# Two groups of tokens, products without bias rows, and one more step between a block's products

**Trace summary.** The page is one execution under the profiler, slowest core; times in us unless marked ns, Lnnn a source line. Parts: engine busy times, 40 slices in busy tenths (PEclk is TensorE's granted clock), DMA queues, the critical chain, the costliest instruction groups (busy, mean ns, idle before and its releaser), DMA issues.

```text
span 875.3 us, 18111 instructions
## 1 busy us (share of the span) xinstructions
PE 692.1 (79%) x4912; PEld 616.1 (70%) x4912; DVE 561.6 (64%) x2118; ACT 325.1 (37%) x797; POOL 463.8 (53%) x703
## 2 busy tenths in 40 slices
PE   3668999698999999977549699999999999990000
PEld 3556878487877778756549699999999999990000
DVE  2744575567686867574456457777777777764655
ACT  1206351344444444332114235555555555550000
POOL 7784999271726363636577303666666666661000
PEclk8959997779898989887759889999999999995555
DMA  5300000342424341313355534555555555545785
GB/s 166 105 3 19 19 1 1 130 144 83 153 91 148 104 152 46 119 48 112 104 180 176 173 107 130 160 160 166 157 165 160 160 159 160 160 123 200 243 253 187
DMA packets 69970, 112.15 MB, mean 128 GB/s; under 512 B 12028, under 2 KB 53826, under 8 KB 69602
## 3 DMA queue, kind: packets, MB, share of 16 engines
q1 hardware_dynamic: 47538, 66.52, 25.5%
q0 software_dynamic: 16768, 40.72, 13.4%
q10 hardware_dynamic: 5568, 3.76, 1.4%
HBM read 61.84 MB, written 51.62 MB: 130 GB/s over the span
## 4 chain that ended last, share of the span: by engine, by line
PE 62%; DVE 11%; POOL 9%; DMA 8%; SPq 4%; issue 3%; ACT 3%; POOLq 0%; DVEq 0%; ACTq 0%
PE bank L1347 12%; DMA yt<-ytok 5%; PE bank L1571 4%; PE bank L1572 3%; PE bank L1573 3%; PE bank L1574 3%; PE bank L1575 3%; PE bank L1576 3%; PE bank L1594 2%; PE bank L1593 2%; PE bank L1595 2%; PE bank L1407 2%; PE bank L1592 2%; PE bank L1389 2%; PE bank L1485 2%
## 5 line engine op out<-in xcount | busy, mean ns | idle before, releaser
L781 POOL DMA_INDIRECT ytok<-ysb,yidx x168 | 161.1, 959 | 142.9 <-DVE yidx L1311 113.1
L761 POOL DMA_INDIRECT xs<-rowbuf,slot_i x160 | 156.0, 975 | 71.3 <-issue 47.1
L1283 DVE TENSOR_TENSOR hl_l<-bank,hl_h 128x512 fp32r<-128x512 f32 x104 | 71.8, 691 | 6.7
L1294 DVE TENSOR_TENSOR a_l<-bank,a_h 128x256 fp32r<-128x256 f32 x104 | 44.1, 424 | 43.9 <-ACT a_h L792 43.5
L1288 DVE TENSOR_TENSOR act_t<-bank,glu 128x256 f32<-128x256 f32 x104 | 44.1, 424 | 43.2 <-ACT glu L921 43.0
L1347 PE MATMUL bank<-ident,xr 128*128 128x128 f32 x416 | 63.9, 278 | 9.7 <-DMA xr<-xd 9.7
L921 ACT ACTIVATE glu<-bank 128x256 f32<-128x256 f32 x104 | 39.9, 384 | 77.2 <-PE bank L1576 71.7
L792 ACT CAST a_h<-bank 128x256 fp32r<-128x256 f32 x104 | 38.8, 373 | 75.2 <-PE bank L1347 75.2
L792 ACT CAST hl_h<-bank 128x512 fp32r<-128x512 f32 x104 | 61.7, 594 | 8.1 <-PE bank L1347 8.1
L1572 PE MATMUL bank<-wx,hl_h 128*128 (+1 forms) x208 | 61.8, 297 | 0.0
L1573 PE MATMUL bank<-wx,hl_l 128*128 (+1 forms) x208 | 58.5, 281 | 0.0
(11 more groups left out here) (391 smaller groups left out, 2057.8 us busy)
## 6 DMA issues: line engine op xcount, KB each, us to landing
xr<-xs SPq DMA_DIRECT2D x168, 144.0 KB
yt<-ytok SPq DMA_DIRECT2D x32, 384.0 KB
xd<-rowbuf SPq DMA_DIRECT2D x8, 640.0 KB, 3.5
xr<-xd SPq DMA_DIRECT2D x20, 256.0 KB
patch_sb<-in_patches_dram SPq DMA_DIRECT2D x8, 384.0 KB
out_dram<-ot ACTq DMA_DIRECT2D x32, 96.0 KB
ytok<-ysb,yidx POOLq DMA_INDIRECT x168
xs<-rowbuf,slot_i POOLq DMA_INDIRECT x160, 2.5
```

The source lines that it names most:

```text
L761: pool.indirect_dma_start(out=xs[turn // GT], in_=rowbuf[turn % 2][:, t, :], in_offset=None, out_offset=bass.IndirectOffsetOnAxis(ap=slot_ ...
L781: pool.indirect_dma_start(out=ytok, in_=ysb[:, n % SLOTS_Y, j, :], in_offset=None, out_offset=bass.IndirectOffsetOnAxis(ap=yidx[:, n % SLO ...
```

**Starting point.**

| what | before |
|---|---|
| time, median of 3 runs | 874.53 us (873.0 to 876.1) |
| the profiled execution's own time | 877.09 us |
| its span in the profile | 875.3 us |
| TensorE busy | 692.1 us (79%) |
| VectorE busy | 561.6 us (64%) |
| ScalarE busy | 325.1 us (37%) |
| GpSimd busy | 463.8 us (53%) |
| mean granted TensorE clock | 0.859 |
| share of TensorE in the chain that ended last | 62% |

**Task.**

```python
h = concat([tok(x), txt(x_txt)], axis=1)
h = h + attn(layernorm(h))
xt = layernorm(h)
scores = softmax(xt @ gate_w + gate_b)
# 4 of 8 groups of two experts, then 4 of the 16 experts
w_full[t, idx] = scores[t, idx] * 2.5
up = silu(einsum('td,edh->teh', xt, Wu) + bu)
gt = einsum('td,edh->teh', xt, Wg) + bg
act = up * gt * w_full[:, :, None]
y = einsum('teh,ehd->td', act, Wd) + w_full @ bd
y = y + (silu(xt @ sWu + sbu) * (xt @ sWg + sbg)) @ sWd + sbd
return h + y
```

**Patch.** There are now two groups of four turns, each with its own sorted table, filler rows and 46 pairs, with 10 shared pairs ahead of them: 112 pairs in all. The 20 tiles of the first group are loaded, added and stored among the pairs of the second, one to a pair. The two products that only added the bias of the up and gate weights are gone: two rows of ones below the 64 rows of the low part meet two rows of bias (high and low part) in a copy of the weights, `wb2`. The down bias of all experts is added in the shared pairs, by a product of the turned routing weights (`wkeep`, `wt`) with the bias, and in no expert pair. The low product waits on its own, the split of the low part is two instructions, and the down products of a pair come two pairs after its first products. The 16 transfers of filler rows go out four to a pair. The copy of the 64 columns in the routing rows moves from GpSimd to ScalarE.

```diff
@@ -56,7 +56,7 @@
 NTRIG = NQ * 10
 
 
-GROUPS = 1
+GROUPS = 2
 GT = TURNS // GROUPS
 TPG = GT * TILES
 TOPK = 4
...
@@ -609,21 +612,21 @@
                     sp.dma_start(xd[turn * TILES * P:(turn + 1) * TILES * P, :].rearrange("(t p) c -> p t c", p=P),
                                  rowbuf[turn % 2][:, :, 0:WCOL]).then_inc(S[f"xd_out{turn}"], 16)
 
-            def init_rows(g):
-
-
-                sp.wait_ge(S["table_ready"], 3 * (g + 1))
-                for e0 in range(0, E, 4):
-                    _, rows = nc.values_load_multi_w_load_instructions(starts[g][0:1, e0:e0 + 4], engines=[ENG.SP],
-                                                                       min_val=0, max_val=DUMMY - P)
-                    for r in rows:
-                        sp.dma_start(xs[g][bass.ds(r, P), :], init_in[g, 0]).then_inc(S[f"init_out{g}"], 16)
+            def init_rows(g, e0):
+                sp.wait_ge(S["table_ready"], 2 * (g + 1))
+                _, rows = nc.values_load_multi_w_load_instructions(starts[g][0:1, e0:e0 + 4], engines=[ENG.SP],
+                                                                   min_val=0, max_val=DUMMY - P)
+                for r in rows:
+                    sp.dma_start(xs[g][bass.ds(r, P), :], init_in[g, 0]).then_inc(S[f"init_out{g}"], 16)
 
             def route(s, turn):
-                if s == 7 and turn == GT - 1 and GROUPS > 1:
-                    init_rows(0)
+                return
 
             def weights(i):
+                if i == 0:
+                    sp.wait_ge(S["bug_ready"], 1)
+                    for k in range(2):
+                        sp.dma_start(bugd[k], bug[k * SLOT:k * SLOT + ES, :].bitcast(F32)).then_inc(S["bug_out"], 16)
                 if i + STAGES < len(staged):
                     load_stage(i + STAGES)
 
...
@@ -635,6 +638,9 @@
                         load_stage(i)
 
             run(sp, image, attend, route, weights)
+
+            def low_weights(e0, e1, name):
+                load(wb2[0:DB, e0:e1, :].bitcast(F32), wx[0:DB, e0:e1, WB:WB + 2 * HID].bitcast(F32), name)
 
             def load_pair(q):
                 kind, g, i = SEQUENCE[q]
...
@@ -643,6 +649,9 @@
                     sp.wait_ge(S["aout_done"], TILES * TURNS)
                     sp.wait_ge(S["x2n_act"], 3 * TURNS)
                     sp.wait_ge(S["x2n_dve"], 2 * TURNS)
+                    sp.wait_ge(S["bug_out"], 32)
+                    load(wb2[DB:DB + 2, :, :].bitcast(F32), bugd, "wb_in")
+                    low_weights(E, ES, "wb_in")
                 if m >= 0:
                     sp.wait_ge(S["y0_ready"], m + 1)
                     sp.wait_ge(S["y1_ready"], m + 1)
...
@@ -655,9 +664,9 @@
                     sp.dma_start(dst[:, :, 0:WCOL], xd[t0:t0 + 2 * P, :].rearrange("(j p) c -> p j c", p=P)).then_inc(S[f"xr_in{q % SLOTS_X}"], 16)
                     return
                 if i == 0:
-                    sp.wait_ge(S["table_ready"], 3 * (g + 1))
-                    sp.wait_ge(S[f"scattered{2 * g}"], 16 * TPG * TOPK // 2)
-                    sp.wait_ge(S[f"scattered{2 * g + 1}"], 16 * TPG * TOPK // 2)
+                    sp.wait_ge(S["table_ready"], 2 * (g + 1))
+                    for k in range(2):
+                        sp.wait_ge(S[f"scattered{2 * g + k}"], 16 * TPG * TOPK // 2)
                     sp.wait_ge(S[f"init_out{g}"], 16 * (1 + E))
                 _, regs = nc.values_load_multi_w_load_instructions(table[g][i:i + 1, 0:4], engines=[ENG.SP],
                                                                    min_val=0, max_val=DUMMY)
...
@@ -682,9 +691,12 @@
                         sp.dma_start(dst[rows], src[rows]).then_inc(S[f"yt_in{k % SLOTS_T}"], 16)
 
             for q in range(NPAIR):
-                if q == INIT_ROWS:
-                    init_rows(GROUPS - 1)
+                kind, g, i = SEQUENCE[q]
+                if kind == "shared" and 0 <= i - INIT_ROWS < 4:
+                    init_rows(g, 4 * (i - INIT_ROWS))
                 load_pair(q)
+                if q == 3:
+                    low_weights(0, E, "wb_experts_in")
                 k = q - FIRST_SUM
                 if 0 <= k < EARLY_SUMS:
                     load_tile(k)
...
@@ -885,6 +893,10 @@
                         act.wait_ge(S[f"xd_out{turn - 2}"], 16)
                     normalize([rowbuf[turn % 2][:, t, 0:D] for t in range(TILES)],
                               [h2[:, tile_of(turn, t), :] for t in range(TILES)], ln[1], range(3), "x2n_act")
+                    act.wait_ge(S["x2n_act"], 3 * (turn + 1))
+                    act.wait_ge(S["x2n_dve"], 2 * (turn + 1))
+                    buf = rowbuf[turn % 2]
+                    copy(buf[:, :, P + DB:WCOL], buf[:, :, P:P + DB], "dup_ready")
 
             def route(s, turn):
                 if s == 0:
...
@@ -924,6 +935,8 @@
             def act_high(q):
                 act.wait_ge(S["at_done"], q + 1)
                 at(act, "dn_done", 2 * (q - 1))
+                if SEQUENCE[q][0] == "shared":
+                    copy(wt[:, q % 2, :], AT_[q % 2][0:ES, 2 * P:4 * P], "wt_ready")
                 copy(a_h[:, q % 2, :], AT_[q % 2][:, 0:2 * P], "ah_ready")
 
             def weigh(q):
...
@@ -950,14 +963,14 @@
                             .then_inc(S[f"out_stored{k % SLOTS_T}"], 16)
 
             split_high(0)
-            for q in range(NPAIR + 1):
-                if q:
-                    act_high(q - 1)
+            for q in range(NPAIR + 2):
                 split_high(q + 1)
                 if q < NPAIR:
                     gate_act(q)
-                if q:
-                    weigh(q - 1)
+                if 1 <= q <= NPAIR:
+                    act_high(q - 1)
+                if q >= 2:
+                    weigh(q - 2)
                 k = q - FIRST_SUM - 1
                 if 0 <= k < EARLY_SUMS:
                     store_tile(k)
...
@@ -1189,6 +1201,8 @@
                     valid = kc[:, K_VALID:K_TOK].unsqueeze(2).to_broadcast([P, TILES, E])
                     own.mark(v.tensor_tensor(kpad[2 * (turn % 2)][:, :, 8:], keep[:, :, :], valid, ALU.mult))
                     own.link(v.tensor_tensor(keep_b[:, :, :], keep[:, :, :], valid, ALU.mult))
+                    own.mark(v.scalar_tensor_tensor(out=wkeep[:, turn * TILES:(turn + 1) * TILES, 0:E], in0=score[:, :, :], scalar=2.5,
+                                                    in1=keep[:, :, :], op0=ALU.mult, op1=ALU.mult))
                     v.scalar_tensor_tensor(out=rowbuf[turn % 2][:, :, WCOL:ROW:2], in0=score[:, :, :], scalar=2.5, in1=keep[:, :, :],
                                            op0=ALU.mult, op1=ALU.mult).then_inc(S["keep_ready"], 1)
                 if s == 5:
...
@@ -1200,6 +1214,9 @@
                         v.tensor_copy(nxt[:, :], kturn[:, :]).then_inc(S["ksum_ready"], 1)
                 if s == 6:
                     dve.wait_ge(S["pos_done"], turn + 1)
+                    if turn % GT == GT - 1:
+                        dve.wait_ge(S["cnt_done"], turn // GT + 1)
+                        own.mark(v.tensor_copy(cnt[:, :], r0[:, 0:E]))
                     if turn >= 2:
                         dve.wait_ge(S[f"scattered{lane(turn - 2)}"], 16 * TILES * TOPK * nth(turn - 2))
                     own.link(v.tensor_tensor(slotv[:, :, :], r1[:, 0:TILES * E].rearrange("p (t e) -> p t e", t=TILES),
...
@@ -1280,7 +1286,12 @@
                     return
                 dve.wait_ge(S["high_ready"], q + 1)
                 at(dve, "ug_done", q - 1)
-                v.tensor_tensor(hl_l[:, q % 2, :], XT[q % 2][:, :], hl_h[:, q % 2, :].bitcast(F32), ALU.subtract).then_inc(S["low_ready"], 1)
+                if q == 0:
+                    own.link(v.memset(hl_l[DB:DB + 2, :, 2 * P:4 * P].bitcast(F32), 1.0))
+                for part, done in ((np.s_[:, 0:2 * P], "low_ready"), (np.s_[0:DB, 2 * P:4 * P], "lowB_ready")):
+                    rows, cols = part
+                    v.tensor_tensor(hl_l[rows, q % 2, cols], XT[q % 2][rows, cols], hl_h[rows, q % 2, cols].bitcast(F32), ALU.subtract)\
+                     .then_inc(S[done], 1)
 
             def gated(q):
                 dve.wait_ge(S["sl_ready"], q + 1)
...
@@ -1325,14 +1336,14 @@
                 v.tensor_tensor(o, o, h2[:, k, :], ALU.add).then_inc(S["sum_ready"], 1)
 
             split_low(0)
-            for q in range(NPAIR + 1):
-                if q:
-                    act_low(q - 1)
+            for q in range(NPAIR + 2):
                 split_low(q + 1)
                 if q < NPAIR:
                     gated(q)
-                if q:
-                    weigh(q - 1)
+                if 1 <= q <= NPAIR:
+                    act_low(q - 1)
+                if q >= 2:
+                    weigh(q - 2)
                 k = q - FIRST_SUM
                 if 0 <= k < EARLY_SUMS:
                     add_up(k)
...
@@ -1542,7 +1553,7 @@
                 if q >= NPAIR:
                     return
```

(121 more changed lines are left out.)

**After the run.** Run time went up by 1.3%.

The kernel became slower: 889.4 us, median of 20 runs, against 874.63 us, median of 20 runs taken beside them. The ratio is 1.0134, 95% interval 1.0109 to 1.0158; disturbed runs are left out of it, so it is a little under the ratio of the two medians. The prediction was 835 us with a range of 815 to 856. The profiled execution took 889.66 us, its span is 887.8 us.

What follows compares the result with a forecast made beforehand. TensorE was taken to set the expert stage's pace, with GpSimd and VectorE close. Pairs 12, filler rows 10 and end 40 us less, with 20 to 25 and about 5 back, were put at some 40 less: 835 us, range 815 to 856.

Steps and rivals of the forecast that it cites:

- I take 2.7 us for an expert pair.: Expert stage: a pair falls from 3.06 to 2.7 us, just above the needs of TensorE, GpSimd and VectorE.
- the extra step had no gap on TensorE to close: Expert pairs: the extra step of distance loosens the chain, but TensorE, busy 274.80 of 280 us, has no gap left.
- 2.6 us a pair was estimated for TensorE alone: Expert pairs: four matmuls fewer save 0.45 us of 3.06 us, leaving TensorE alone at about 2.6 us a pair.
- The rival pace that the prediction named: Expert pairs: GpSimd, with two scatters of 0.96 us and 0.31 us before, needs 2.54 us a pair; no own chance given.
- Its account of how the kernel could become slower: Whole kernel: pairs stay at 3.06 us, sums cost as much as at the end, second filler stall 15 us; about 900 us, chance 0.04.
- Shared pairs were taken at 2.9 us: Shared pairs: the 20 pairs, which gain transposes, take about 2.9 us each, 58 us in all.
- the 10 us forecast: Load queue: some 10 us of the filler rows' 15.29 us block reached TensorE; spread over four pairs they are hidden.
- 40 were forecast: End of the kernel: half of the 81 us of summing 40 tiles moves among the pairs, 40 us less.
- 20 to 25 were forecast: Sums among the pairs: 1.23 us of VectorE a tile and shared DMA engines put back 20 to 25 us.
- 5 us for tables: Table of the first group and earlier bias loads: together they put back about 5 us.
- 12, 10 and 40 us less and 25 to 30 back: Whole kernel: savings from pairs, filler rows and end, against costs of sums, table and bias loads; stated total some 40 us less.

**Why the prediction was wrong.**

- **The main cause: the extra step keeps the row slots too long, and the loads come late.** With the down products two pairs behind the first products, a pair's rows stay in one of six slots for four pair times. Reading the table, issuing and landing took 5.8 us more at the pair that was followed, and that must fit into the two pair times that are left, 2.9 us a pair at least. So 44 expert pairs of the first group took 3.07 us each, the 3.10 us of before, although TensorE's own work on a pair had fallen to 2.49 us. Two more slots and nothing else brought 889.4 us down to 852.4 us, faster than before the change (0.973 of it, interval 0.9655 to 0.9805). Taking the extra step back with six slots brought 860.6 us (0.982). Either alone turns the loss into a gain. Counted in the profiles from the first turn of rows to the last weighing, the stage of the pairs took 382.8 us, with two more slots 347.2 and with the step taken back 356.0.
- **The step that failed: "I take 2.7 us for an expert pair."** The prediction compared the busy time of TensorE, GpSimd and VectorE, and added that the extra step had no gap on TensorE to close. It never asked which buffer the step holds longer. The loop of slot, load and release has no row of its own in a table of busy times, and it had slack before: a slot was free for 8.3 us on average ahead of its next turn, and is for 5.5 us now. The pairs took 3.07 us, not 2.7. The size of the gain on TensorE was right or even low: 2.6 us a pair was estimated for TensorE alone, and 2.49 us was reached where rows came in time. "No gap left to close" held only with the bias products in place: without them and without the step 0.31 us pass between the first products and the down products, and the pairs take 2.74 us. The rival pace that the prediction named, 2.54 us of GpSimd's scatters, was read rightly: with two more slots the scatters follow one another at 2.54 us a pair for 80 us, with no gap above 0.5 us. Its account of how the kernel could become slower did name pairs that stay at 3.06 us, but with no mechanism for it.
- **Shared pairs were taken at 2.9 us and took 4.11 us.** The bias product of full f32 operands takes 0.51 us a block where the product before took 0.11, and two transposes come on top; over 20 pairs it is 24 us. Leaving this bias out brought 881.8 us with six slots, no gain clear of noise, because the pairs then waited for rows instead; with eight slots it gave back 16 us (852.4 to 836.0 us). That this last time lies at the forecast of 835 us is luck: the kernel lacks the bias, and its pairs were faster than forecast in one group and slower in the other.
- **The filler rows.** The wait behind them, 9.66 us in one piece before, is gone in the first group. In the second group the ten shared pairs took 44.5 us against 41.2 in the first, so in the changed kernel most of the 10 us forecast came. With eight slots and without the bias the two took 40.8 and 24.9 us: there TensorE waits for rows again in the second group, where four filler rows, a pair and a tile take 5.4 us of the queue.
- **The sums and the end.** The end fell by 33.5 us, 40 were forecast. The 16 pairs that ran beside sums took 3.65 us against 3.00 for the 25 pairs behind them, 10 us more, 20 to 25 were forecast. The end gave 6.5 us less and the sums cost 10 to 15 us less than forecast, so these two errors nearly balance out, by chance.
- **Two groups.** With the bias products and the order of before, two groups took 888 us, 1.3% more than one. With the new order and eight slots, one group took 845.9 us and two 852.4 us, no gain shown. The prediction's own terms for it (40 us less, 20 to 25 back, eight pairs of 2.7 us, 5 us for tables) add up to a loss of 7 to 12 us, and that was about right; the gain that it forecast lay in the pace of the pairs and in the filler rows, and the pace is the term that did not come. Its terms as written, 12, 10 and 40 us less and 25 to 30 back, add up to 32 to 37 us, where it took 40; that is a small part of the miss of 54 us.
- **What stays open.** The first turn of rows came 4 us later in the profile. In the six traces with two groups it came between 452 and 460 us, in the two with one group at 445 and 450, so two groups seem to lengthen the part ahead of it, by some 8 us on average; why, no run tells.

**What to carry to other kernels.**

When a stage is moved one step back in a software pipeline, count for each buffer how many steps it is now held, and how many are left for its reload: slots times the period must cover the hold plus queue, issue and landing. That sum has to be made at the new, shorter period, since the time for queue, issue and landing does not shrink with it: a faster loop can need more slots even where nothing else changes. When one limit is lifted, the next may stand close behind it, here GpSimd's scatters at 2.54 us a pair against TensorE's 2.49. A product that is moved out of the inner loop is to be costed in the precision in which it will run there.

**What the runs showed of the hardware.**

A transfer of 144 KB for 128 rows took 2.45 and 3.68 us from its issue to its landing at two places (567.78 and 576.24), while the DMA engines were only half busy (share 0.53 from 515 to 640 us). With two more slots the same engines carried 190 GB/s in place of 159 (share 0.63), so it was not their bandwidth that held the pairs at 3.07 us, but how early a load could start. The load queue spent 1.4 us of a pair on reading four numbers of a table and readying them (574.13 to 575.53); its two issues came 0.5 us apart (575.72 and 576.24). A product of full f32 with only 17 rows and 192 columns took 0.51 us, over four times the 0.11 us of an fp32r product with 128 rows and the same columns.
